# VectorE alone evicts the first message table, and index columns are worked out behind it

## The edit

VectorE takes all 25 blocks straight from PSUM with the bias added in the same instruction, and ScalarE and GpSimd have no part in it. TensorE makes all blocks ahead of its other products. `idx4` is worked out ahead of the table, from the tiles without their copies; all other index columns come behind the table. GpSimd waits for `idx4` and the records before it gathers, and for `idx1` only after the four steps. The integer copy of the destinations lies in another buffer.

```diff
@@ sync
-                    if n < BY_POOL:
-                        sp.wait_ge(mt_pb, n + 1)
-                    else:
-                        sp.wait_ge(mt_vb, n + 1 - BY_POOL)
+                    sp.wait_ge(mt_vb, n + 1)
                     sp.dma_start(rows[n], first_buf[n]).then_inc(mt_dma[n % RING], 16)
@@ gpsimd
-            for n in range(BY_POOL):
-                pool.wait_ge(mt_ac, n + 1)
-                nc.gpsimd.tensor_tensor(first_buf[n], first_buf[n], brow[:, 0:512], ALU.add).then_inc(mt_pb, 1)
-            pool.wait_ge(s_dv, DV["i_1"])
+            pool.wait_ge(s_dv, DV["i_4"])
+            pool.wait_ge(s_ac, AC["r_a10"])
             for s in range(STEPS):
...
                     new_state(nc.gpsimd, pool, s, c, hT, hT)
+            pool.wait_ge(s_dv, DV["i_1"])
@@ scalar
-            act.wait_ge(s_dv, DV["w_dst"])
-            for n in range(WIN):
-                act.wait_ge(in_mm, n + 1)
-                nc.scalar.activation(first_buf[n], ps[:, 4 + n % RING, :], ACT.Copy).then_inc(mt_ac, 1)
@@ vector
-            step("w_dst", V.tensor_copy(raw_i[0:1, 0, :], rec[0:1, 0:TILES, F_DST]))
+            dst_i = pw[0:1, 0, 0:TILES].bitcast(I32)
+            step("i_4", V.scalar_tensor_tensor(idx4[:, 0:TILES], R[:, :, F_SRC], float(ET), R[:, :, F_T4],
+                                               ALU.mult, ALU.add))
+            for n in range(WIN):
+                dve.wait_ge(in_mm, n + 1)
+                V.tensor_tensor(first_buf[n], ps[:, 4 + n % RING, :], brow[:, 0:512], ALU.add).then_inc(mt_vb, 1)
+            step("w_dst", V.tensor_copy(dst_i, rec[0:1, 0:TILES, F_DST]))
...
-            step("i_4", V.scalar_tensor_tensor(idx4[:, :], rec[:, :, F_SRC], float(ET), rec[:, :, F_T4],
-                                               ALU.mult, ALU.add))
...
-            for n in range(BY_POOL, WIN):
-                dve.wait_ge(mt_ac, n + 1)
-                V.tensor_tensor(first_buf[n], first_buf[n], brow[:, 0:512], ALU.add).then_inc(mt_vb, 1)
@@ tensor
                     if n >= RING:
-                        pe.wait_ge(mt_ac, n - RING + 1)
+                        pe.wait_ge(mt_vb, n - RING + 1)
                     mm(ps[:, 4 + n % RING, :], hT[:, n * P:(n + 1) * P], w("L0_WmsgT", 0, 4)).then_inc(in_mm, 1)
+            first_table(*range(WIN))
             pe.wait_ge(s_dv, DV["w_th"])
             step("fd", mm(ps[:, 1, 0:TILES], ones[0:1, :], rec[0:1, 0:TILES, F_DST]))
-            first_table(0)
...
-            first_table(1, 2)
...
-            first_table(*range(3, WIN))
...
-            pe.wait_ge(mt_ac, WIN)
+            pe.wait_ge(mt_vb, WIN)
```

More of the change, by code:

```diff
@@ L61 @@
 STEPS = 4
-BY_POOL = 17
 EX_DV = 6
@@ L287, in build @@
         mt_ev = sem("mt_ev")
-        mt_ac = sem("mt_ac")
-        mt_pb = sem("mt_pb")
         mt_vb = sem("mt_vb")
@@ L1032, in _ @@
                 dve.wait_ge(srt_ld, 16 * SORT_N)
-            step("w_dst", V.tensor_copy(raw_i[0:1, 0, :], rec[0:1, 0:TILES, F_DST]))
+            dst_i = pw[0:1, 0, 0:TILES].bitcast(I32)
[5 more added lines that the diff above has]
+            step("w_dst", V.tensor_copy(dst_i, rec[0:1, 0:TILES, F_DST]))
             after("w_dst")
-            step("w_col", V.tensor_scalar(cols[0:1, 0:TILES], raw_i[0:1, 0, :], 7, 7, ALU.arith_shift_right,
+            step("w_col", V.tensor_scalar(cols[0:1, 0:TILES], dst_i, 7, 7, ALU.arith_shift_right,
                                           ALU.logical_shift_left))
```

## The program it belongs to

```python
m = (embedding @ W_msg.T + b_msg).reshape(n, N_EDGE_TYPES, DIM)   # 3125 x 4 x 128
q = m[src, etype]                                                 # one row per edge
r = segment_sum(q, dst, num_segments=n)
embedding = gru_cell(r, embedding)                                # four times
```

## The kernel as it stood

| what | value |
|---|---|
| median of three executions | 4314.5 us (4305.17 to 4315.24) |
| the profiled execution, its own time | 4308.27 us |
| its span | 4306.1 us |
| GpSimd busy | 2773.2 us (64%) |
| TensorE busy | 2866.4 us (67%) |
| VectorE busy | 1810.6 us (42%) |
| ScalarE busy | 947.5 us (22%) |

### One profiled run, no edit

One profiled execution on the slowest core, in us unless ns is written; L12 is line 12 of the kernel. 1 busy time (PEld: TensorE's weight loads), 2 busy tenths in 40 slices (PEclk: granted clock), 3 DMA queues, 4 the chain that ended last, 5 costly groups with the idle time before them and its releaser, 6 DMA issues. The chain is left out here.

```text
span 4306.1 us, 51197 instructions
## 1 busy us (share of the span) xinstructions
PE 2866.4 (67%) x12128; PEld 2161.1 (50%) x12129; DVE 1810.6 (42%) x4815; ACT 947.5 (22%) x3063; POOL 2773.2 (64%) x2899
## 2 busy tenths in 40 slices
PE   6555585556756558666677787775566766664697
PEld 3444444444444444444446676544444456554574
DVE  5222252222522225444463333422222766667874
ACT  4111131111311113111122222321111211111334
POOL 5777767777677776777737777367776377774000
PEclk9777797776977779787789999977777888887799
DMA  4212222121211122112212112111111245453340
GB/s 167 53 53 52 53 87 52 52 52 52 87 52 52 52 52 87 52 52 53 52 36 63 52 53 53 28 52 52 52 52 45 65 153 157 153 157 107 108 147 15
DMA packets 141570, 308.74 MB, mean 72 GB/s; under 512 B 48723, under 2 KB 63258, under 8 KB 140986
## 3 DMA queue, kind: packets, MB, share of 16 engines
q0 software_dynamic: 95040, 208.45, 17.9%
q1 hardware_dynamic: 46458, 99.48, 6.7%
HBM read 246.11 MB, written 61.63 MB: 71 GB/s over the span
## 5 line engine op out<-in xcount | busy, mean ns | idle before, releaser
L635 POOL DMA_INDIRECT ring<-m_tab,idx x1564 | 1487.4, 951 | 505.4 <-issue 475.1
L1668 PE MATMUL ps<-nodes,ring 128*128 128x256 f32 (+1 forms) x2776 | 876.0, 480 | 495.3 <-DMA ring<-m_tab,idx 372.8
L1668 PE MATMUL ps<-oh,ring 128*128 128x256 f32 (+1 forms) x2814 | 876.8, 475 | 472.2 <-DMA ring<-m_tab,idx 367.9
L757 ACT ACTIVATE ring<-ring 128x128 f32 x2346 | 506.1, 295 | 2244.8 <-DMA ring<-m_tab,idx 1566.5
L1668 PEld LDWEIGHTS ps<-nodes,ring 128*128 128x128 f32 x2776 | 630.2, 250 | 642.0 <-issue 537.7
L1668 PEld LDWEIGHTS ps<-oh,ring 128*128 128x128 f32 x2814 | 632.9, 248 | 618.9 <-issue 504.7
L635 POOL DMA_INDIRECT ring<-x_tab,idx x782 | 741.4, 948 | 247.2 <-issue 235.9
L1137 DVE TENSOR_SCALAR oh<-iota,dl 128x256 f32<-128x256 f32 x1200 | 367.9, 377 | 921.8 <-PE ps L1668 921.3
L1137 DVE TENSOR_SCALAR nodes<-iota,dl 128x256 f32<-128x256 f32 x1180 | 358.3, 374 | 840.8 <-PE ps L1668 840.6
L635 POOL DMA_INDIRECT ring<-kv_tab,idx x416 | 405.6, 975 | 133.3 <-issue 126.4
L645 POOL TENSOR_TENSOR small<-small,bc 128x4 f32<-128x4 f32 (+1 forms) x28 | 29.6, 1056 | 471.2 <-DVE small L1244 469.2
(11 more groups left out here) (280 smaller groups left out, 2661.1 us busy)
## 6 DMA issues: line engine op xcount, KB each, us to landing
ve_dr<-pw SPq DMA_DIRECT2D x52, 512.0 KB, 3.0
ring<-ve_dr SPq DMA_DIRECT2D x52, 512.0 KB, 3.4
ring<-m_tab,idx POOLq DMA_INDIRECT x1564, 2.5
m_tab<-ring SPq DMA_DIRECT2D x75, 256.0 KB, 2.1
ring<-x_tab,idx POOLq DMA_INDIRECT x782, 2.5
ring<-kv_tab,idx POOLq DMA_INDIRECT x416
nodes<-in_xT SPq DMA_DIRECT2D x2, 1600.0 KB, 13.5
kv_tab<-nodes SPq DMA_DIRECT2D x25, 128.0 KB, 1.7
```

The costliest lines, as they stand in the source:

```text
L635: pool.indirect_dma_start(rows[:, j, :], None, table, bass.IndirectOffsetOnAxis(ap=idx[:, wave * WV + j:wave * WV + j + 1], axis=0)).then_ ...
L757: ins = nc.scalar.activation(ring_flat[:, ds(r[j], P)], rows[:, j, :], ACT.Copy)
L1668: return T.matmul(o, lhsT, rhs, start=start, stop=stop, skip_group_check=True)
```

## A guess before measuring

GpSimd's gathers were taken to pace the first pass: starting some 18 us earlier, they wait at the fifth wave for TensorE's first wave, so 8 us remain, rounded to 9. Predicted 4305 us, range 4297 to 4313.

## Timing with the edit

The edit hardly moved the run time (-0.37%).

| | before | after |
|---|---|---|
| median, five runs each | 4305.64 us (4303.88 to 4315.24) | 4291.59 us (4286.89 to 4300.03) |
| the profiled execution | 4308.27 us | 4300.03 us |
| its span | 4306.1 us | 4298.0 us |
| GpSimd busy | 2773.2 us | 2745.1 us |
| ScalarE busy | 947.5 us | 932.7 us |

The ratio is 0.9963, with a 95% interval of 0.995 to 0.9976: about 16 us faster, between 10 and 22; the medians are 14.05 us apart. The prediction was 4305 us, 4297 to 4313. The 33rd gather is the 33rd indirect DMA of GpSimd, the first of the fifth wave.

What follows compares the result with a forecast made beforehand.

Steps and rivals of the forecast that it cites:

- GpSimd's gathers pace the first pass, and a shift of it reaches the end: First pass: 391 GpSimd gathers about 1.25 us apart set its pace; a shift reaches the end nearly whole.
- The table ends near 42.5 us, the gathers start near 45: TensorE's 25 blocks, started at about 16.4 us, end near 42.5; store near 45, gathering some 18 us earlier.
- Four waves of buffers hold GpSimd back: GpSimd can issue 32 gathers, 40 us, then waits from 85 to 95 for TensorE to use the first wave.
- The preparation behind the table takes 20 us: VectorE's preparation, now behind the table, takes 20 us; local columns ready at 62.5, first wave used up at 94 to 95.
- The old 21.5 us: VectorE's preparation before the change, from 16.3 to 37.8 us, from which the 20 us were taken.
- From the start of the record copies at 63 to the end of the first wave it is 31 us: ScalarE's thirteen record copies start near 63 us; TensorE's first wave is used up 31 us later, at 94 to 95.
- 8 of the 18 us remain, rounded to 9: GpSimd's fifth wave moves from 103 to 95 us: 8 of 18 us, rounded to 9 for shorter VectorE instructions.
- The baseline: The time of the kernel before from which the 9 us were taken: 4314.5 us, median of three runs.
- The way to the other side: Gathers stretch VectorE's preparation behind the table, the first wave is used up only near 110 us, time 4321 us.

## Review

### Why the time fell, and why the prediction missed its size

**The main cause.** The fifth wave of GpSimd's gathers in step one (a wave is eight gathers, and TensorE's wave is the sums over them) goes out 11.3 us earlier (92.27 instead of 103.56 us), and the passes, which follow one another, keep it: step two starts 10.8 us earlier and the second layer 12.0. The kernel got 14 us faster between medians (10 to 22 by the interval), so the 2.8 us beyond the 11.3 are within the spread. Two things make up the 11.3. The table is in DRAM 19.7 us earlier, because TensorE makes its 25 blocks in one run from 16.1 us and VectorE takes each from PSUM in 0.69 us. And 8.4 of the 19.7 are not used: there are buffers for four waves, GpSimd fills them by 84.4 us and waits 7.9 us for TensorE's first wave (it paused 0.3 there before), and its 32 gathers took 0.8 us longer. With the start of the gathers alone set back to 63.3 us, all else changed, the kernel took 4307.89 us against 4308.97 before (ratio 0.9999, 0.9989 to 1.0009). With the start set back by 6.0 us, to 49.4, nothing was lost: the fifth wave went out at 90.8 us and step two began 1.7 us ahead of the changed kernel's (4295.61 us, ratio 0.9965). These places in the traces show the cause; the times agree with it, to about 5 us.

**Neither half alone does it.** With TensorE's blocks first, but ScalarE copying them and GpSimd and VectorE adding the bias as before, VectorE's adds ran beside GpSimd's at 1.29 us instead of 0.61 and the ratio was 0.9994 (0.9986 to 1.0003). With VectorE taking all blocks, but behind its index work and with TensorE's blocks where they stood, the table came last, the first gather went out at 67.7 us, and the ratio was 0.9998 (0.9989 to 1.0008).

**The prediction, point by point.**

- *GpSimd's gathers pace the first pass, and a shift of it reaches the end.* Held: 11.3 us at the fifth wave, 10.8 at step two, 11.0 at step four.
- *The table ends near 42.5 us, the gathers start near 45.* Mis-sized by 2.4 and 1.7: VectorE was done at 40.1 and the first gather went out at 43.3. Five to seven blocks had been expected at TensorE's slow pace; from the third eviction on, at 20.5 us, they came 0.86 us apart.
- *Four waves of buffers hold GpSimd back, from 85 until TensorE's first wave is used up.* Held: it waited from 84.4.
- *The preparation behind the table takes 20 us (21.5 before, less a 0.9 us product and 0.6 for contention), the local columns are ready at 62.5, the first wave ends at 94 to 95.* This is the term of the gain that failed. From the last eviction (40.1) to the local columns (57.8) it took 17.7. With the table's 2.4 us the columns were ready 4.7 us earlier than forecast. The old 21.5 us held a wait that the new place doesn't have. VectorE's loop of record copies waits for ScalarE's copy of the records; before, that copy ended at 24.5 us and the loop began at 25.65, 1.98 us behind VectorE's last instruction. After, ScalarE had been done since 24.7 us and the loop began 0.21 us behind: 1.8 us less. GpSimd's adds were not the reason: in the kernel that evicts with VectorE in the old order, where GpSimd adds nothing, the loop began at 25.71, again 1.15 us behind ScalarE's copy. Contention with the adds was 1.0 us, where 0.6 had been allowed: the columns of types took 1.51 us beside them and 0.51 now. The smaller terms nearly cancel.
- *From the start of the record copies at 63 to the end of the first wave it is 31 us.* The copies began at 59.0, and it took 33.0, of which 1.7 are the wave itself (5.41 us instead of 3.72). So it ended at 92.0. The wave before ended at 93.5; the prediction read 93.3, which changes nothing.
- *8 of the 18 us remain, rounded to 9.* It was 11.3 of 19.7. The start's extra 1.7 us went into the wait; what counted was the first wave, done 2 to 3 us earlier than forecast, and 0.6 by which the fifth wave before stood at 103.6 instead of 103.
- *The baseline.* The 9 us were taken off 4314.5, the median of three runs; over five it was 4305.6, over 23 later ones 4309.4. Of the miss of 13.4 us (4305 against 4291.6) this is the larger part, 8.9; the gain's size is 5.0, and rounding took 0.5 off. The range had been drawn about the one number of three that stood near the top of its spread: a gain of 14 us off 4314.5 would have been inside it, and so would this result with the range drawn about 4305.6 less 9.
- *The way to the other side: gathers stretch the preparation beside them.* Did not come: it took 17.7 us beside gathers and 17.6 in the kernel whose first gather was held back to 63.3 us. The gathers were stretched a little: 32 of them took 40.6 us before, 41.4 to 42.2 beside VectorE's index work, and 40.8 and 41.1 in the two kernels that began them behind it, or nearly so.

The wait in the old 21.5 us, before and after: ScalarE's copy of the records, VectorE's last copy ahead of its loop, and the start of the loop:

```profile
21.05 3.45 ACT L694 ACTIVATE rec<-ring 128x3910 f32<-128x3910 f32 x1
...
23.12 0.54 DVE L1078 COPY pw<-ps 1x391 f32<-1x391 f32 x1
...
25.65 4.78 DVE L1083 TENSOR_SCALAR rec<-rec  x16 [1.98 <-issue]
```
```profile
21.21 3.47 ACT L687 ACTIVATE rec<-ring 128x3910 f32<-128x3910 f32 x1
...
46.36 0.54 DVE L1073 COPY pw<-ps 1x391 f32<-1x391 f32 x1
47.11 0.66 DVE L1078 TENSOR_SCALAR rec<-rec  x3 [0.21 <-issue]
```

The index copies of before, and the same after, as the profile shows them (GpSimd adding beside the first three, gathering beside the others; only the first of each three stands ahead of the local columns):

```profile
35.51 1.51 DVE L1090 CAST t9b<-rec 128x416 bf16<-128x416 f32 x1
...
38.73 1.24 DVE L1096 COPY iota<-cst 128x128 f32<-128x128 f32 x1
...
42.59 1.32 DVE L1101 CAST dl<-nodes 128x403 f32<-128x403 int32 x1
```
```profile
56.49 0.51 DVE L1083 CAST t9b<-rec 128x416 bf16<-128x416 f32 x1
...
58.55 0.21 DVE L1089 COPY iota<-cst 128x128 f32<-128x128 f32 x1
...
59.27 0.37 DVE L1094 CAST dl<-nodes 128x403 f32<-128x403 int32 x1
```

The Trainium skill, SBUF — State Buffer, section "SBUF: two separate sides", has VectorE and GpSimd share one pair of ports, held whole by one of them for an instruction: a VectorE instruction in a two-port mode, or with two SBUF inputs against a GpSimd one that reads SBUF, waits for a GpSimd one that holds the pair. The traces agree: a VectorE copy of 0.21 us lasts about as long as one of GpSimd's adds (1.24 against 1.44, the mean of the 17), and an add of two SBUF tiles goes from 0.61 to 1.29 us. The instruction that ends the local columns, with one of its inputs in PSUM, took 0.87 us beside the adds and 0.84 without them.

**What stays open.** Whether the later stages give back part of a shift, or these medians are too coarse for 5 us, is not settled. With VectorE's loop of 24 record copies replaced by one copy, the fifth wave went out at 85.3 us, 7.0 ahead of the changed kernel's, but the time was 4292.63 us with the same ratio of 0.9963. Against the kernel whose first gather is held back to 49.4 us, measured beside it, its lead was 5.5 us at the fifth wave, 4.5 at step two, 2.1 at the second layer and 0.0 at the last gather in the two profiles, and 3.0 between the medians. With the new eviction in the old order step two was 5.7 us late and the time 0.5 us less. Executions of one kernel lie 5 to 20 us apart, and the pause between the gathers of the second and the third layer alone differed by 10 us between profiles (78.7 to 88.7).

### What to carry to other kernels

When a producer starts earlier, count what its buffers let it do before its consumer is ready: the gain is the smaller of two amounts, not the shift of the start. One is the producer's shift (here 19.7 us); the other is the consumer's own shift plus the slack that the producer had before (here 1.5 plus 10.1 us, and 11.3 came of it). Ask what the consumer's first turn waits for; work that was moved out of the producer's way often lies there. Before costing moved work from old rows, take out the waits that its new place won't have (1.8 us here), and look at what ran beside it: a copy of 1.24 us beside another engine's adds took 0.21 without them. And for a gain below the spread of the baseline, take the middle of that spread, not the median of three.

### What the runs showed of the hardware

- VectorE from PSUM with a bias row from SBUF took 0.69 us for a 128x512 block, nearly the 0.61 of two SBUF inputs with GpSimd idle, and half of the 1.29 with GpSimd adding. GpSimd was idle beside the 0.69 too: no run has it beside GpSimd's adds.
- TensorE's first wave of sums took 3.72 us in four of the eight profiles and 5.41 in the other four, with the same code. Over 85 to 90 us the granted clock was 1.00 of 2.4 GHz in the kernel whose first gather is held back to 49.4 us (3.72) and 0.75 in the changed kernel (5.41), which means time at the level of 1.2 GHz; TensorE had been busy nearly without a gap since 68 us in both. In the changed kernel GpSimd waits for just this wave, so these 1.7 us of clock are, by estimate, 1.7 us at the fifth wave. What decides it, the runs don't show.

The same five-microsecond stretch in the changed kernel and in that one (stretch and its us, then busy us of PE, PEld, DVE, ACT, POOL, with instructions, granted clock, DMA share, GB/s):

```profile
85.00:90.00 5.00, 5.00 (x17) 3.33 (x18) 0.00 (x0) 3.87 (x19) 0.00 (x0) 0.75 0.06 15
```
```profile
85.00:90.00 5.00, 5.00 (x23) 3.60 (x22) 0.00 (x0) 3.98 (x19) 3.78 (x5) 1.00 0.20 53
```
